# A third pair of weight chunks by seven products, and a search that shares its counting differently between VectorE and ScalarE

### What is the reference?

```python
    def _L0_attn_ref(x, w_gate, w_up, w_down):
...
        s = jax.nn.silu(jnp.einsum('bsh,ih->bsi', x, w_gate))
        B, S, I = s.shape
        k = int(K_FACTOR * I)
        _, idx = jax.lax.top_k(-jnp.abs(s), k)
...
        flat = flat.at[rows, idx.reshape(B * S, k)].set(0.0)
        s = flat.reshape(B, S, I)
        s = s * jnp.einsum('bsh,ih->bsi', x, w_up)
        return jnp.einsum('bsi,hi->bsh', s, w_down)

    def _L0_ffn_ref(hidden_states, gate_w, up_w, down_w, fc1_w, fc2_w, expert_w, ln_gamma, ln_beta):
...
        logits = jnp.einsum('bsh,he->bse', hidden_states, gate_w)
        routing_weights, selected_experts = jax.lax.top_k(logits, K)
        h = jax.nn.relu(jnp.einsum('bsh,hi->bsi', hidden_states, up_w)) ** 2
        shared_out = jnp.einsum('bsi,ih->bsh', h, down_w)
        x_latent = jnp.einsum('bsh,hl->bsl', hidden_states, fc1_w)
        expert_out = jnp.einsum('bsl,lm->bsm', x_latent, expert_w)
        moe_out = expert_out * jnp.sum(routing_weights, axis=-1, keepdims=True)
        routed_out = jnp.einsum('bsl,lh->bsh', moe_out, fc2_w)
        return _layernorm(shared_out + routed_out, ln_gamma, ln_beta)
    x = L0_attn_x
    xn = _layernorm(x, axis=-1)
    x = x + _L0_attn_ref(xn, L0_attn_w_gate, L0_attn_w_up, L0_attn_w_down) + _L0_ffn_ref(xn, L0_ffn_gate_w, ...)
    return x
```

### What was edited?

Gate chunk 4 and up chunk 4 become a third pair: in the first block their granules are interleaved as a pair, in the later ones they are computed by seven products (28 granules of six matmuls instead of 16 of twelve), and VectorE combines the up half into `prod` and applies the signs there with `sign_up`. The search starts behind the third pair; in every step whose number leaves 3 on division by four ScalarE counts three tiles and VectorE one, and four steps stand in 11 granules instead of 12. The up product no longer stands between the fourth hidden chunk and the shared columns; the last two shared columns take turns by halves of four granules. In the later blocks GpSimd instead of VectorE subtracts the hidden remainders, and the first latent operand lies in `acc`.

```diff
-FAST = 2
+PAIRS = [(("gate", 0), ("gate", 1)), (("gate", 2), ("gate", 3)), (("gate", GC - 2), ("up", GC - 2))]
+FAST = len(PAIRS)
...
-PRODUCT_BANK = [[4, 6, 0, 2, 4, 6, 0], [2, 4, 6, 4, 6, 0, 2]]
+PRODUCT_BANK = [[4, 6, 0, 2, 4, 6, 0], [2, 4, 6, 4, 6, 0, 2], [4, 6, 0, 4, 6, 0, 2]]
...
-_gates = [(("gate", GC - 1), HK), (("gate", GC - 2), HK)]
+_tail = (("gate", GC - 1), HK)
 _rest = [(("latent", 0), HK), (("hidden", 0), HK), (("hidden", 1), HK),
           (("routed", 0), LK), (("routed", 1), LK), (("shared", 0), HK), (("shared", 1), HK),
-          (("hidden", 2), HK), (("hidden", 3), HK), (("up", GC - 2), HK), (("shared", 2), HK), (("shared", 3), HK)]
+          (("hidden", 2), HK), (("hidden", 3), HK), (("shared", 2), HK), (("shared", 3), HK)]
...
+VECTOR_TILES = [range(1) if k % 4 == 3 else range(2) for k in range(BITS)]
+STEP_AT = [sum(2 if i % 4 == 1 else 3 for i in range(k)) for k in range(BITS + 1)]
...
+        at = [m for m, g in enumerate(found) if g.step in (("shared", 2), ("shared", 3))]
+        found[at[0]:at[-1] + 1] = [found[m] for m in sorted(at, key=lambda m: (found[m].k // HALF, m))]
...
-        self.search_at = {end[_gates[1][0]] + LAG + 1 + 3 * k: k for k in range(BITS)}
...
+            last = end["fast", FAST - 1, len(PRODUCTS) - 1]
...
+            self.fast_at.update({last + 2: (FAST - 1, 5), last + 3: (FAST - 1, 6)})
...
+            self.signs_at[last + 4] = (FAST - 1, 6)
+            first = last + 5
+        else:
+            first = end[_tail[0]] + LAG + 1
+        self.search_at = {first + STEP_AT[k]: k for k in range(BITS)}
...
-        self.hidden_at = {end[("hidden", i)] + LAG + 1 + 2 * t: (i, t) for i in range(SC) for t in range(TILES)}
+        self.hidden_at = {end[("hidden", i)] + LAG + 1 + (2 if i < 2 else 1) * t: (i, t) for i in range(SC) for t in range(TILES)}
...
-NV = TILES // 2
-NS = TILES - NV
-VECTOR_TILES, SCALAR_TILES = range(NV), range(NV, TILES)
+SCALAR_TILES = [range(len(tiles), TILES) for tiles in VECTOR_TILES]
...
-        latent = [over("latent0", [P, LK, N], F32R, u_at + 2 * HK * N * 4), over("latent1", [P, LK, N], F32R, rows_at)]
+        latent = [over("latent0", [P, TILES, HID], F32R, acc_at)[:, :, N:], over("latent1", [P, LK, N], F32R, rows_at)]
...
+                        if b:
+                            pool.wait_ge(squared, b * SC * TILES + i * TILES + t + 1)
+                            pool.tensor_tensor(hidden[1][:, n, :], squares[:, n, :], hidden[0][:, n, :],
+                                               ALU.subtract).then_inc(hidden_lo, 1)
...
+                if kind == "routed" and i == 1:
+                    act.wait_ge(bank_filled, filled(b, (*name, TILES - 1)))
...
+            def sign_up(b):
+
+                ks = slice(4 * (GC - 2), 4 * (GC - 1))
+                dve.wait_ge(signs_done, b * (GC + 1) + PLANS[b].signs_before[GC - 2] + 1)
+                for j in range(2):
+                    for q in (4, 5):
+                        bank, value = emptied(b, ("fast", FAST - 1, q, j))
+                        dve.wait_ge(bank_emptied[bank], value)
+                dve.scalar_tensor_tensor(out=prod[:, ks, :, :], in0=positive[:, ks, :, :], scalar=-1.0,
+                                         in1=prod[:, ks, :, :], op0=ALU.add, op1=ALU.mult).then_inc(up_signed, 1)
...
-                    if m - SQUARE_LAG - 1 in plan.hidden_at:
+                    if b == 0 and m - SQUARE_LAG - 1 in plan.hidden_at:
```

More of the change, by code:

```diff
@@ L67 @@
 Granule = namedtuple("Granule", "step k key tiles opens closes source")
-_gates = [(("gate", GC - 1), HK), (("gate", GC - 2), HK)]
+_tail = (("gate", GC - 1), HK)
 _rest = [(("latent", 0), HK), (("hidden", 0), HK), (("hidden", 1), HK),
           (("routed", 0), LK), (("routed", 1), LK), (("shared", 0), HK), (("shared", 1), HK),
-          (("hidden", 2), HK), (("hidden", 3), HK), (("up", GC - 2), HK), (("shared", 2), HK), (("shared", 3), HK)]
+          (("hidden", 2), HK), (("hidden", 3), HK), (("shared", 2), HK), (("shared", 3), HK)]
 _rest += [(("up", c), HK) for c in range(GC - 2)]
 _rest += [(("out", 0), GK), (("out", 1), GK)]
-SET = {("gate", c): c % 2 for c in range(2 * FAST)}
-SET.update({name: s % 2 for s, (name, n) in enumerate(_gates + _rest)})
+SET = {name: s for pair in PAIRS for s, name in enumerate(pair)}
+SET.update({name: s % 2 for s, (name, n) in enumerate([_tail] + _rest)})
 GROUPS = [GC - 2, GC - 1, *range(GC - 2)]
@@ L85, in _first_pair @@
     for n in range(4 * HALF):
-        c, k = 2 * p + n % 4 // 2, n // 4 + n % 2 * HALF
-        found.append(Granule(("pair", p), n, ("gate", c), range(TILES), k == 0, n // 4 == HALF - 1 and n % 2 == 1,
-                             (("gate", c), k)))
+        name, k = PAIRS[p][n % 4 // 2], n // 4 + n % 2 * HALF
+        found.append(Granule(("pair", p), n, name, range(TILES), k == 0, n // 4 == HALF - 1 and n % 2 == 1, (name, k)))
     return found
@@ L100, in _fast_pair @@
             else:
-                source = (("gate", 2 * p + int(right[2]) - 1), k + HALF * (int(right[1]) - 1))
+                source = (PAIRS[p][int(right[2]) - 1], k + HALF * (int(right[1]) - 1))
             found.append(Granule(("fast", p), HALF * q + k, ("fast", p, q), range(2), k == 0, k == HALF - 1, source))
@@ L115, in __init__ @@
         self.later = later
-        found = []
-        if later:
-            found += _plain(*_gates[0])
+        found = _plain(*_tail) if later else []
         for p in range(FAST):
             found += _fast_pair(p) if later else _first_pair(p)
-        for step in _gates[later:] + _rest:
+        for step in ([] if later else [_tail]) + _rest:
             found += _plain(*step)
+        at = [m for m, g in enumerate(found) if g.step in (("shared", 2), ("shared", 3))]
+        found[at[0]:at[-1] + 1] = [found[m] for m in sorted(at, key=lambda m: (found[m].k // HALF, m))]
         self.granules = found
@@ L133, in __init__ @@
         self.read_at = {end[key] + LAG: key for key in end if key[0] in ("gate", "latent", "routed", "shared")}
+        self.read_up_at = {end[key] + (2 if key[1] in (0, GROUPS[-1]) else LAG): key for key in end if key[0] == "up"}
         if later:
-            del self.read_at[end[_gates[0][0]] + LAG]
-            self.read_at[end[_gates[0][0]] + FAST_LAG] = _gates[0][0]
-        self.read_up_at = {end[("up", g)] + (2 if g in (0, GROUPS[-1]) else LAG): ("up", g) for g in range(GC - 1)}
-        self.search_at = {end[_gates[1][0]] + LAG + 1 + 3 * k: k for k in range(BITS)}
[L140 to L144, removed]
+            del self.read_at[end[_tail[0]] + LAG]
+            self.read_at[end[_tail[0]] + FAST_LAG] = _tail[0]
+            last = end["fast", FAST - 1, len(PRODUCTS) - 1]
+            self.fast_at = {end["fast", p, q] + FAST_LAG: (p, q) for p in range(FAST) for q in range(len(PRODUCTS))
+                            if end["fast", p, q] + FAST_LAG < last + 2}
+            self.fast_at.update({last + 2: (FAST - 1, 5), last + 3: (FAST - 1, 6)})
+            self.signs_at = {end["fast", p, q] + FAST_LAG + 3: (p, q) for p in range(FAST - 1) for q in (5, 6)}
+            self.signs_at[last + 4] = (FAST - 1, 6)
[3 more added lines that the diff above has]
+        self.search_at = {first + STEP_AT[k]: k for k in range(BITS)}
+        self.search_from, self.search_end = first, first + STEP_AT[BITS]
+        order = [GC - 1, 1, 0, 3, 2, 4] if later else list(range(GC))
+        self.signs_before = {c: i + (i > order.index(GC - 1)) for i, c in enumerate(order)}
+        self.mask_at = {max(self.search_end + 1 + i, end[("up", g)] + LAG + 1 if g < GC - 2 else 0): g
                         for i, g in enumerate(GROUPS[:-1])}
@@ L159, in __init__ @@
         self.tokens_load += [out1 + 7, out1 + 11]
-        if later:
-            self.fast_at = {end[("fast", p, q)] + FAST_LAG: (p, q) for p in range(FAST) for q in range(len(PRODUCTS))}
-            self.signs_at = {end[("fast", p, q)] + FAST_LAG + 3: (p, q) for p in range(FAST) for q in (5, 6)}
 TURN_AFTER = [5, 9, 13, 17]
@@ L328, in sum_count, with counts_before @@
     return len(SUM_ORDER) * (b - 1) + SUM_ORDER.index((i, j)) + 1
+FAST_SILUS = 4 * (GC - 1)
 MAG_STEPS = (GC - 1) + 4
 def searched(k):
-    return 1 + k * (2 + NV)
+    return 1 + sum(2 + len(tiles) for tiles in VECTOR_TILES[:k])
+def counts_before(k):
+    return sum(len(tiles) for tiles in SCALAR_TILES[:k])
 SEARCHES = searched(BITS) + TILES + 4
@@ L376, in program @@
         squares = over("squares", [P, HK, N], F32, u_at + HK * N * 4)
-        latent = [over("latent0", [P, LK, N], F32R, u_at + 2 * HK * N * 4), over("latent1", [P, LK, N], F32R, rows_at)]
-        assert 2 * HK * N + LK * N <= (GK - 2) * TILES * P
+        latent = [over("latent0", [P, TILES, HID], F32R, acc_at)[:, :, N:], over("latent1", [P, LK, N], F32R, rows_at)]
+        assert LK == TILES and HID == 2 * N
         expert_raw = over("expert_raw", [P, LK, N], F32, a_at)
@@ L443, in program @@
         fast_silu = sem("fast_silu")
```

(52 more changed lines are left out.)

### Where does the old version spend its time?

One profiled execution on the slowest core, in us unless ns is written; L12 is line 12 of the kernel. 1 busy time (PEld: TensorE's weight loads), 2 busy tenths in 40 slices (PEclk: granted clock), 3 DMA queues, 4 the chain that ended last, 5 costly groups with the idle time before them and its releaser, 6 DMA issues.

```text
span 2343.4 us, 27578 instructions
## 1 busy us (share of the span) xinstructions
PE 2330.9 (99%) x10576; PEld 1940.5 (83%) x10576; DVE 1602.3 (68%) x1797; ACT 1054.3 (45%) x1199; POOL 710.4 (30%) x598
## 2 busy tenths in 40 slices
PE   8999999999999999999999999999999999999999
PEld 6888888888888888888888888888888888888887
DVE  4349999976255999876235699986723478997650
ACT  3248776133244877602124586740213368773010
POOL 5467878796450101040034010104004301000500
PEclk9999999999999999999999999999999999999999
DMA  7798889879886665655777666665667765556555
GB/s 284 283 391 293 292 271 324 292 241 316 279 294 199 193 195 192 214 191 187 235 247 245 208 193 194 194 210 189 206 218 259 251 192 195 194 193 213 183 189 180
DMA packets 182020, 545.83 MB, mean 233 GB/s; under 512 B 19328, under 2 KB 28544, under 8 KB 181888
## 3 DMA queue, kind: packets, MB, share of 16 engines
q1 hardware_dynamic: 181888, 544.06, 69.2%
HBM read 419.14 MB, written 124.85 MB: 232 GB/s over the span
## 4 chain that ended last, share of the span: by engine, by line
PE 99%; DMA 0%; DVE 0%; POOL 0%; DVEq 0%; ACT 0%; issue 0%
PE bank L880 32%; PE bank L882 32%; PE bank L881 32%; PE bank L900 2%; PE bank L891 1%; PE bank L973 0%; PE bank L974 0%; DMA rows<-x_dram 0%; DVEq L1035 0%; POOL expert L650 0%; DVE stats L1034 0%; POOL fc L654 0%; DVE acc L1275 0%; ACT expert L815 0%; DVE mv L1036 0%
## 5 line engine op out<-in xcount | busy, mean ns | idle before, releaser
L1204 DVE TENSOR_SCALAR_CACHE_REDUCE junk_v<-mag,cand 128x2816 bf16<-128x2816 f32 x248 | 780.3, 3146 | 8.8
L729 ACT ACTIVATE junk_s<-mag,cand 128x2816 uint8<-128x2816 f32 x248 | 655.6, 2644 | 222.6 <-DVE cand L1196 202.1
L880 PE MATMUL bank<-w,tok 128*128 128x512 f32 (+1 forms) x1108 | 426.3, 385 | 0.0
L882 PE MATMUL bank<-w,tok 128*128 128x512 f32 (+1 forms) x1108 | 424.9, 384 | 0.0
L881 PE MATMUL bank<-w,tok 128*128 128x512 f32 (+1 forms) x1108 | 424.8, 383 | 0.0
L679 POOL TENSOR_TENSOR w<-raw,w 128x512 fp32r<-128x512 f32 (+1 forms) x196 | 268.6, 1374 | 77.3 <-ACT w L717 67.6
L880 PE MATMUL bank<-w,prod_t 128*128 128x512 f32 x672 | 269.4, 401 | 0.0
L691 POOL TENSOR_TENSOR squares<-squares 128x512 f32<-128x512 f32 x64 | 69.0, 1078 | 640.4 <-ACT hidden L809 640.3
L882 PE MATMUL bank<-w,prod_t 128*128 128x512 f32 x672 | 262.8, 391 | 0.0
L881 PE MATMUL bank<-w,prod_t 128*128 128x512 f32 x672 | 261.9, 390 | 0.0
L880 PE MATMUL bank<-tok,w 128*128 128x512 f32 x640 | 249.0, 389 | 0.0
(11 more groups left out here) (140 smaller groups left out, 3307.4 us busy)
## 6 DMA issues: line engine op xcount, KB each, us to landing
w<-split_w SPq DMA_DIRECT2D x546, 512.0 KB, 4.2
split_w<-w SPq DMA_DIRECT2D x196, 512.0 KB, 4.9
w_more<-split_w SPq DMA_DIRECT2D x42, 512.0 KB, 4.9
w<-mixed_w SPq DMA_DIRECT2D x78, 256.0 KB, 3.2
rows<-x_dram SPq DMA_DIRECT2D x32, 512.0 KB, 5.2
raw<-w_down_dram SPq DMA_DIRECT2D x44, 256.0 KB, 4.0
raw<-w_up_dram SPq DMA_DIRECT2D x40, 256.0 KB, 3.5
w<-split_w SPq DMA_DIRECT2D x24, 392.0 KB, 3.7
```

The lines of the kernel that those rows point to most:

```text
L729: act.activation(junk_s[:, :, :], mag[:, :, t, :], ACT.Sign, scale=-1.0, bias=cand[:, t:t + 1], accum_out=cnt[:, t:t + 1]).then_inc(counte ...
L880: pe.matmul(out, left[0], right[0], start=first, stop=False)
L882: return pe.matmul(out, left[1], right[0], start=False, stop=last)
L1204: dve.tensor_scalar(junk_v[:, :, :], mag[:, :, t, :], cand[:, t:t + 1], float(1 - (GATED - KEPT)), ALU.is_lt, ALU.add, accum_out=cnt[:, t: ...
```

### What were the times without the change?

| | |
|---|---|
| time, median of 3 | 2346.05 us (2345.66 to 2346.59) |
| the profiled execution: its own time / its span | 2345.21 us / 2343.4 us |
| TensorE matmul, busy | 2330.9 us (99%), 10576 matmuls |
| VectorE, busy | 1602.3 us (68%) |
| ScalarE, busy | 1054.3 us (45%) |
| GpSimd, busy | 710.4 us (30%) |
| DMA | 545.83 MB, mean 233 GB/s |
| chain of waits that ended last | PE 99% |

### Faster or slower?

The edit cost 1.5% of the run time.

| | before | after |
|---|---|---|
| time, median | 2345.86 us (4 runs, 2344.93 to 2346.59) | 2381.98 us (4 runs, 2380.95 to 2382.9) |
| ratio | | 1.0153, 95% interval 1.0137 to 1.0169 |
| the profiled execution's span | 2343.4 us | 2378.9 us |
| TensorE matmul, busy / matmuls | 2330.9 us / 10576 | 2326.9 us / 10504 |
| VectorE / ScalarE / GpSimd, busy | 1602 / 1054 / 710 us | 1535 / 1161 / 819 us |

A forecast was written before the change was run, and what follows sets the result against it. The prediction took the kernel as bound by TensorE: 16.3 us saved by 72 fewer matmuls, against about 45 us of waits less 8 taken back by later slack, gave 2367 us, slower, range 2327 to 2386.

The forecast's parts named there:

- The saving: In each of the three later blocks 168 matmuls instead of 192: 72 fewer, 16.3 us, alone giving about 2330 us.
- The three-tile step: In the search, a step with three tiles on ScalarE lasts about 9.2 us, against 6.85 us with two on each side.
- The waits in the later blocks: TensorE waits 8 to 10 us in each later block for the fourth hidden chunk's banks, which ScalarE reads after step 22.
- The 8 us that later slack was to give back: Of about 45 us of TensorE waits over all blocks, later slack takes back 8 us.
- The waits in the first block: TensorE waits 15 to 20 us in the first block, where VectorE still makes the hidden remainders.
- The other side: Reads fit VectorE's gaps in three-tile steps, TensorE never waits: 2330 us; faster by over 0.2% had chance 0.32.

### Why was the prediction right in direction and low in size?

The prediction was 2367 us, slower, within 2327 to 2386; measured were 2381.98. It set 16.3 us saved against some 27 of waits in the later blocks and 15 to 20 in the first, of which 8 would come back: 21 us slower. The blocks show 16.3 saved, about 15 lost in the later blocks, 36.9 in the first and nothing given back: 36 us. One loss was taken too large and the other too small; that they partly cancel is luck.

**The main cause.** In the first block the threshold search no longer keeps up with the granules of TensorE (most of them twelve matmuls on one piece of a weight). With every count of the search there on half the columns, and nothing else altered that runs, that block took 592.2 us instead of 621.5, without a wait from 200 us on: 29.3 of the 36.9 us that it lost; the other 7.6 lie at its start. The change packs the 31 steps into 85 granules instead of 93, since the eight granules of the up chunk now stand ahead of the search, and makes seven steps longer. ScalarE then reads the hidden chunks late, GpSimd stands 21.86 us in front of a square behind which the next weights' parts wait in its order, and TensorE stands 10.72 us for the weights.

**The saving: right.** The prediction took 24 matmuls in each of three blocks at 0.226 us, 16.3 us. With every step again counting two tiles on VectorE and two on ScalarE (two-tile steps throughout), the later blocks lasted 568.3, 568.7 and 564.7 us where before they took 573.7, 573.9 and 570.2: 16.1 us.

**The three-tile step: right.** A step with three tiles on ScalarE and one on VectorE was put at 9.2 us against 6.85 for a step of two and two; it lasts 8.83 us (362.61 to 371.44). VectorE stands idle for 5.27 us of it, and ScalarE, which had time to spare, becomes the slower side. With two-tile steps throughout the kernel took 2357.01 us, 25.0 less: 8.8 us in the first block and about 5 in each later one.

**The waits in the later blocks: right in place, too large in size.** Foreseen was a wait of 8 to 10 us where the fourth shared column wants the banks of the fourth hidden chunk. TensorE waits there, 2.06 us in the second block, and 2.20 us where the first up chunk wants the third shared column's banks; in all 4.6 to 4.9 us a block. The estimate had 23 steps of the search at 169 us, and 17 on top for the reads between them, against 177 us that the order of granules gives. In the second block ScalarE reads those banks 180.1 us after the search's start (797.35 to 977.47), and TensorE wants them after 178.6:

```profile
977.47 2.04 ACT L824 ACTIVATE squares<-bank 128x512 f32<-128x512 f32 x4
...
975.75 0.39 PE L910 MATMUL bank<-w,hidden 128*128 128x512 f32 x1
978.19 0.47 PE L908 MATMUL bank<-w,hidden 128*128 128x512 f32 x1 [2.06 <-ACT squares L824]
```

Eighteen steps of 6.85 us and five of 8.83 are 167.4 us, so the reads cost about 13, not 17. They did not fall into the gaps of 5 us that the three-tile steps leave on VectorE: its three reads of 2.48 us before that point stand in two-tile steps and lengthen each by 2.2 us (907.03 to 916.09, 9.06 instead of 6.85). It is ScalarE's reads, 20.5 us in all, that cost less than they last, about 7 us; a two-tile step leaves that engine some 1.2 us (6.85 less two counts of 2.83). The 8 us that later slack was to give back do not show: the first block lost what its waits and its slow matmuls sum to.

**The waits in the first block: the step that failed in size.** Foreseen were 15 to 20 us, for VectorE's hidden remainders; the block lost 36.9. Four things were missing:

- The start. The first block has to form and store the weight sums of a third pair, four stores of 1 MB, while it stores the weights themselves. With these sums neither formed nor stored (the later blocks then load another pair's) the kernel took 2374.38 us, 7.6 less, and TensorE's waits at 130 to 190 us were gone but for one of 1.6 us. The prediction had no term for this; forming and storing were not tested apart.
- The step in this block. The prediction took 6.85 us for a two-tile step from the second block. In the first, two such steps without a read in between take 7.87 and 7.88 us, because VectorE's two small instructions that settle the bit (`refused`, `cand`) are longer:

```profile
303.76 0.54 DVE L1235 SCALAR_TENSOR_TENSOR cand<-cand,refused 128x4 int32<-128x4 int32 x1
...
310.78 0.82 DVE L1232 TENSOR_SCALAR refused<-cnt 128x4 int32<-128x4 f32 x1
311.63 0.54 DVE L1235 SCALAR_TENSOR_TENSOR cand<-cand,refused 128x4 int32<-128x4 int32 x1
...
318.66 0.82 DVE L1232 TENSOR_SCALAR refused<-cnt 128x4 int32<-128x4 f32 x1
319.51 0.53 DVE L1235 SCALAR_TENSOR_TENSOR cand<-cand,refused 128x4 int32<-128x4 int32 x1
```

On the mean the two together take 0.36 us a step more than in the second block, by estimate 11 us over 31 steps. They were no shorter before the change, when the window was wider; no run took this away alone, so its share of the 36.9 us stays open.

- GpSimd's order. The prediction had TensorE wait for banks. The longest wait, 10.72 of the 21.6 us that TensorE waited in this block from 200 us on, was for weights, from a third engine that stands in line. The Trainium skill, in "TensorE: Matmul & The Clock Gate", section "Architectural detail: the array is 16× 32×32, not 1× 128×128", calls the queue of each of GpSimd's cores a strict first-in first-out; the 21.86 us in front of a square, with weights' parts behind it, agree with that.
- The clock. From 379.4 to 383.9 us it is 0.50, the lower of the two levels (1.2 GHz), after TensorE had stood for 10.72 us, and matmuls start 0.43 us apart (382.11 to 382.54) instead of 0.226. Together with shorter such stretches this makes about 7 us, the 36.9 less 29.9 of idle gaps. The Trainium skill, in "TensorE: Matmul & The Clock Gate", section "Part 1: The HAM clock gate (the "warmup" mystery)", has 426.7 ns between the starts of matmuls of 512 columns at the lower level; the trace's 0.43 us agree.

**What is left without the three-tile steps.** With two-tile steps throughout the first block still lost 28.1 us. Of these 7.6 are its start. With eight more granules in its search window (21.7 us of spare matmuls) the block grew by only 8.4 us, so some 13 us hang on the shorter window; with GpSimd instead of VectorE making the hidden remainders it got 5.1 us shorter, and TensorE then waited for GpSimd in 13 places for 11.3 us. No run had both, so whether the two overlap, and how the last few microseconds divide between VectorE's load, GpSimd's and the tight banks, stays open.

**The other side.** The rival was that the engines take the reads in the gaps and TensorE never waits, at 2330 us. After the change the later blocks keep 0.3 to 0.5 us of the 5.4 that each saves; with two-tile steps throughout they keep all of it. No experiment brought the first block below 592.2 us, 7.6 above before, and none came below the time before: the best, two-tile steps with GpSimd making the first block's hidden remainders, took 2350.98 us, a ratio of 1.002 (1.001 to 1.003). No run joined the 592.2 us to the 16.1 saved in the later blocks; the two together would lie some 8.5 us below before, an estimate, and with a search in the first block that counts half the columns.

### What carries over to other kernels?

A kernel whose TensorE never waits can have side engines that only just keep up, so work moved ahead of such a chain has to be priced by the window that it takes from the chain: here 72 saved matmuls (16 us) met a first block that saved none of them and lost 36.9 us. Where the first pass also prepares data, cost it as a stage of its own. Balance a step that two engines share by its longer side (8.83 against 6.85 us), not by the load that one of them gets rid of, time it in the stage where it has to fit (7.87 us in the first block, 6.85 in the second), and look for the engine whose in-order queue has a late job in front of an urgent one.

### What did the runs show of the hardware?

VectorE's small instructions take longer in the first block, where GpSimd is busy (160 of 225 us), than in the second, where it has little to do (37 of 220 us). Groups of VectorE after the change, 205 to 430 us and then 790 to 1010 us (count, then busy us and mean ns):

```profile
L1232 DVE TENSOR_SCALAR refused<-cnt 128x4 int32<-128x4 f32 x26 | 11.5, 442 | 34.3 <-ACT junk_s L751 33.5
L1235 DVE SCALAR_TENSOR_TENSOR cand<-cand,refused 128x4 int32<-128x4 int32 x26 | 8.2, 315 | 0.9
...
L1232 DVE TENSOR_SCALAR refused<-cnt 128x4 int32<-128x4 f32 x27 | 6.2, 230 | 40.4 <-ACT junk_s L751 39.0
L1235 DVE SCALAR_TENSOR_TENSOR cand<-cand,refused 128x4 int32<-128x4 int32 x27 | 4.4, 163 | 0.9
```

Before the change it was the same, 555 and 402 ns in the first block against 226 and 163 in the second. With two-tile steps throughout the two took 479 and 411 ns in the first block, and with GpSimd taking over the hidden remainders there as well 545 and 519, GpSimd then busy for 184 us of the 225. The counts themselves are 3146 ns on the mean in both blocks. That GpSimd's work is what stretches them is the likely reading, from where it happens; no run took GpSimd's work away by itself.
